# Moving the transposes and the spread products behind other TensorE work in two expert layers

**Profile.** The page is one execution under the profiler, slowest core; times in us unless marked ns, Lnnn a source line. Parts: engine busy times, 40 slices in busy tenths (PEclk is TensorE's granted clock), DMA queues, the critical chain, the costliest instruction groups (busy, mean ns, idle before and its releaser), DMA issues.

```text
span 202.3 us, 3039 instructions
## 1 busy us (share of the span) xinstructions
PE 189.9 (94%) x1105; PEld 90.4 (45%) x1113; DVE 122.9 (61%) x342; ACT 124.9 (62%) x206; POOL 42.6 (21%) x60
## 2 busy tenths in 40 slices
PE   7999799889999999899999999999999998699994
PEld 2564222246977866423222346533225496242321
DVE  1358678995750543682824534487575688668565
ACT  2443888646245571876577570497786684588773
POOL 7851100000000000200995000020750022020570
DMA  6999500000000000000000000000000000000001
GB/s 206 369 410 404 209 3 2 0 0 3 0 5 0 0 0 3 0 3 2 0 0 0 0 3 0 0 0 0 0 5 2 0 0 5 0 0 0 0 3 52
DMA packets 3087, 8.54 MB, mean 42 GB/s; under 512 B 520, under 2 KB 1040, under 8 KB 2944
## 3 DMA queue, kind: packets, MB, share of 16 engines
q1 hardware_dynamic: 2736, 7.73, 10.1%
q0 software_dynamic: 192, 0.48, 0.7%
q10 hardware_dynamic: 144, 0.13, 0.3%
HBM read 8.08 MB, written 0.26 MB: 41 GB/s over the span
## 4 chain that ended last, share of the span: by engine, by line
PE 75%; DVE 12%; ACT 5%; issue 3%; POOL 2%; POOLq 1%; DVEq 0%; ACTq 0%
PE bank L413 16%; PE banks L364 8%; PE banks L295 7%; PE banks L365 6%; PE banks L590 6%; PE bank L306 4%; PE banks L348 4%; PE bank L300 3%; POOL total L1452 2%; PE banks L538 2%; PE bank L375 2%; PE bank L660 2%; PE bank L520 2%; ACT hidden L770 2%; PE banks L551 1%
## 5 line engine op out<-in xcount | busy, mean ns | idle before, releaser
L770 ACT ACTIVATE hidden<-banks,pack_l 128x1024 f32<-128x1024 f32 x40 | 44.4, 1113 | 17.0 <-PE banks L365 16.9
L413 PE MATMUL bank<-hidden,w 128*64 128x512 f32 (+1 forms) x160 | 41.4, 596 | 1.5 <-ACT hidden L770 1.5
L295 PE MATMUL banks<-idle_work 128*128 128x512 bf16 x99 | 27.0, 407 | 2.0 <-DVE idle_work L1053 1.2
L364 PE MATMUL banks<-split_x,w_hi 128*128 128x512 f16 x64 | 24.6, 384 | 0.0
L365 PE MATMUL banks<-split_x,w_lo 128*128 128x512 f16 x64 | 24.3, 379 | 0.0
L1443 POOL CAST split_x<-normed 64x256 f16<-64x256 f32 x8 | 3.9, 494 | 96.2 <-DVE normed L935 91.9
L733 ACT ACTIVATE squares<-bank 128x256 f32<-128x256 f32 x18 | 6.9, 383 | 24.1 <-PE bank L300 22.8
L1452 POOL TENSOR_TENSOR total<-total,term 128x512 f32<-128x512 f32 x12 | 17.1, 1424 | 1.9 <-DVE term L1030 1.3
L295 PEld LDWEIGHTS banks<-idle_work 128*128 128x128 bf16 x106 | 10.4, 103 | 14.5 <-issue 4.8
L364 PEld LDWEIGHTS banks<-split_x,w_hi 128*128 128x128 f16 x64 | 6.2, 97 | 23.2 <-issue 14.2
L413 PEld LDWEIGHTS bank<-hidden,w 128*64 128x64 f32 x160 | 7.9, 134 | 18.8 <-issue 16.5
(11 more groups left out here) (310 smaller groups left out, 322.6 us busy)
## 6 DMA issues: line engine op xcount, KB each, us to landing
w_stage<-in_w SPq DMA_DIRECT2D x3, 512.0 KB, 13.6
w_stage<-in_w SPq DMA_DIRECT2D x1, 1024.0 KB, 9.6
conv<-in_conv SPq DMA_DIRECT2D x1, 800.0 KB, 8.1
w<-in_w SPq DMA_DIRECT2D x3, 256.0 KB, 13.8
w<-in_w SPq DMA_DIRECT2D x1, 512.0 KB, 10.4
toeplitz<-in_toeplitz SPq DMA_DIRECT2D x1, 512.0 KB, 11.2
gauss<-in_gauss SPq DMA_DIRECT2D x1, 512.0 KB, 12.7
pack_l<-in_pack_l SPq DMA_DIRECT2D x1, 469.0 KB, 11.9
```

The lines of the kernel that those rows point to most:

```text
L295: mm(out, idle_work[:, 0:128], idle_work[:, 0:cols], start=True, stop=True)
L364: mm(out, w1_hi[l][:, at:at + 128], split_x[h][:, :], start=True, stop=False)
L413: last = mm(out[64 * h:64 * h + 64, cut], w2[l][:, (f * NE + e) * CH:(f * NE + e + 1) * CH], hidden[v % 3][:, h * 512 + cut.start:h * 512 ...
L770: act(hidden[u % 3][:, :], both[u % 2][:, :], ACT.Gelu, bias=P(f"l{l}", "e_b1")[:, e * fc + f:e * fc + f + 1]).then_inc(S["moe_gelu"], 1)
```

**Starting point.**

- median of 3 runs: 204.16 us (203.76 to 204.27)
- profiled execution, its own time: 204.11 us
- span of its trace: 202.3 us
- TensorE matmul busy: 189.9 us (94%)
- ScalarE busy: 124.9 us (62%)
- VectorE busy: 122.9 us (61%)
- GpSimd busy: 42.6 us (21%)
- granted TensorE clock: 1.00
- chain that ended last: PE 75%, DVE 12%, ACT 5%, issue 3%, POOL 2%

**Computes.**

```python
logits = norm(x) @ gate_w + gate_b              # 1024 tokens, 8 experts
p = softmax(logits)
w_dense = the two largest p of each token, at their experts, 0 elsewhere
h = gelu(norm(x) @ W1[e] + b1[e], exact)        # 64 -> 128, each e
y[e] = h @ W2[e] + b2[e]                        # 128 -> 64
out = x + sum over e of w_dense[:, e] * y[e]
```

**Change tried.** Only the order of TensorE's program in layers 2 and 3 changes. Layer 1, where `fc` is 2, keeps its order. The transposes move from the end of unit 3 to between the up and the down product of unit 4, and the three spread pairs move from ahead of the down product of their unit to behind it.

```diff
                     for p in range(NE // 2 - 1):
-                        if pair_at(p) == u and (fc > 1) == after_down:
+                        if pair_at(p) == u and after_down:
                             wide_pair(p)
...
+                def transposes():
+
+                    pe.wait_ge(S["route_parts"], l)
+                    for i in range(TILES):
+                        last = tr(bank[7][0:112, :].bitcast(BF16)[:, i * 128:(i + 1) * 128],
+                                  parts[:, i * 112:(i + 1) * 112], ident16[:, :])
+                    last.then_inc(S["route_transposed"], 1)
...
-                    wides(u, False)
+                    if l and fc == 1 and u == TRANSPOSE_AT + 1:
+                        transposes()
                     if u:
                         down(u - 1)
                     wides(u, True)
-                    if l and u == TRANSPOSE_AT + (fc > 1):
-                        pe.wait_ge(S["route_parts"], l)
-                        for i in range(TILES):
-                            last = tr(bank[7][0:112, :].bitcast(BF16)[:, i * 128:(i + 1) * 128],
-                                      parts[:, i * 112:(i + 1) * 112], ident16[:, :])
-                        last.then_inc(S["route_transposed"], 1)
+                    if l and fc > 1 and u == TRANSPOSE_AT + 1:
+                        transposes()
```

**Effect.** The edit cost 1.0% of the run time.

| | before | after |
|---|---|---|
| time, median of 4 runs | 203.96 us (203.74 to 204.27) | 205.99 us (205.77 to 206.17) |
| span of the profiled execution | 202.3 us | 204.4 us |
| TensorE busy | 189.9 us | 191.0 us |
| GpSimd busy | 42.6 us | 42.6 us |

The kernel became slower: the ratio is 1.0104, with a 95% interval of 1.0081 to 1.0128, so about 2.0 us. The time before is now the median of four runs, 203.96 us; the 204.16 us given further up is the median of the first three. The ratios of the experiments further down are taken against 203.92 us, the median of 13 runs of the kernel before.

The account below looks back on a forecast made before the run. The prediction took GpSimd's serial sums, started by the first spread pair, to release each layer's tail, with TensorE back to back. A start 1.0 us later in two layers adds 2.0 us, 204.16 to 206.1 us, range 205.5 to 206.6.

Parts of the forecast that it names:

- TensorE is back to back, so moving work between its units gains nothing, and the 0.83 us ahead of the transposes is the weight loader's: Second half of an expert layer: reordering TensorE's products saves none of its time; 0.83 us lies under a running down product.
- all units start when they did: TensorE in the expert layers: the units after the change start at their old times.
- The first spread pair comes 1.0 us late, and so does GpSimd: First spread pair, behind a down product of 1.08 us: about 1.0 us later, with VectorE's terms and GpSimd's start.
- GpSimd's sums run without a pause, so the late start passes to the tail: GpSimd's running sum, 1.27 + 5.34 us: its last sum releases the layer's tail, which ends 1.0 us later.
- Nothing behind the layer absorbs it, so it counts twice, 2.0 us: Ends of layers 2 and 3, dependency chains into next norm and output: 2 x 1.0 = 2.0 us, 204.16 to 206.1 us.
- A hole of 0.75 us opens ahead of the spread of expert 6 and would alone be worth 1.5 us: TensorE in unit 6, waiting for expert 4's term: overlaps GpSimd's longer delay; alone, with quicker GpSimd sums, 205.7 us.
- VectorE's slack ahead of the tail: VectorE before the tail's first addition: 0.27 us of idling noted; the hole's 1.5 us lets none of its delay be absorbed.
- If the 0.83 us were true idle time, two layers would win 1.6 us: TensorE ahead of the transposes: counter-case, also needing slack in the tail, 202.5 us; faster by over 0.3% had chance 0.03.

**Why the prediction was right.**

**The main cause.** Putting the spread products of experts 0 and 1 behind a down product of 1.01 us started them 0.95 us later in layers 2 and 3. The terms that VectorE makes from them (expert outputs times spread weights), and GpSimd's five back-to-back sums of these terms, 1.35 us each, start to start, moved by the same time, and VectorE begins a layer's last steps only when the fifth sum is there: that step came 0.93 us later (18.17 instead of 17.24 us after the layer's first up product). Each layer took 0.94 to 0.96 us longer, 1.90 us in all, of a measured 203.96 to 205.99 us. Two runs show it from both sides. The change also opened a hole in TensorE's work: the spread of expert 6 now waits 0.78 us for the term of expert 4. With the spreads of experts 4 and 5 alone put back ahead of their down product, TensorE's wait shrank to 0.41 us, but each layer still took 21.62 us (21.61 us in the changed kernel) and VectorE waited 0.79 us for GpSimd instead of 0.41; the kernel took 206.16 us. With GpSimd's fifth sum then cut to 8 of its 512 columns, which leaves most of the term of expert 4 out of the result, and nothing else changed, each layer took 20.93 us, 0.69 us less, and the kernel 204.15 us. Of these last 2.0 us, 1.38 us are the layers'; the rest is not the sum's, for the trace with the full sum also has a fall of TensorE's clock, 1.04 us in a mixer, and reached layer 2 0.30 us earlier. No run moved the first spread pair alone: that it is the pair which counts is read from the trace, where each later sum starts 1.35 us after the one before, with no wait.

Point by point:

- *TensorE is back to back, so moving work between its units gains nothing, and the 0.83 us ahead of the transposes is the weight loader's.* Right to 0.07 us as to the transposes and up to the up product of expert 6. After the change the next up product starts 10.61 us into the layer, before 10.66 us. With the transposes left in their old place and the spreads moved, each layer took 21.68 instead of 21.61 us, so moving the transposes behind an up product is worth 0.07 us. What the prediction drew from it, that all units start when they did, does not hold for the last one: the up product of expert 7 came 0.79 us late, behind the hole that the prediction itself expected. The row that says "PEld idle 0.83, ended by DVE" is no bubble: the matmuls of the down product ran through it, from 139.26 us to the transposes' start at 140.29 us. The Trainium skill (TensorE: Matmul & The Clock Gate, "Step-by-step: what each phase is for") says that loads of weights may be pulled ahead of matmuls in flight while the matmuls stay in program order. The trace agrees: in the changed kernel the transposes' weight loads begin at 141.10 us, in the very moment in which the last matmul of the up product starts, and their matmuls at 141.31 us.
- *The first spread pair comes 1.0 us late, and so does GpSimd.* Right: 0.95 us. The down product is 1.01 us, and the 0.07 us of the transposes come off.
- *GpSimd's sums run without a pause, so the late start passes to the tail.* Right: 5.31 us for four sums, before 5.34 us. The Trainium skill (GPSIMD Engine Reference, "Elementwise — side-by-side cycle accounting") has a two-input f32 addition 1.96 times as long on GpSimd as on VectorE at 2,048 columns; at this kernel's 512 the rows agree roughly, 1.27 against 0.69 us, 1.84 times. It is GpSimd that paces the sum here: the first four terms come in pairs 2.30 us apart (143.07 and 145.37 us), and GpSimd takes 2 x 1.35 = 2.70 us for two.
- *Nothing behind the layer absorbs it, so it counts twice, 2.0 us.* Right, and a little large: 0.94 us in layer 2 and 0.96 us in layer 3, 1.90 us together, and the mixer between them, from layer 2's last addition to layer 3's first up product, is 26.18 us before and 26.19 us after. That the medians lie 2.03 us apart, closer to the forecast than the layers do, is luck: between the two profiled executions 0.17 us arose ahead of layer 2, where nothing was changed.
- *A hole of 0.75 us opens ahead of the spread of expert 6 and would alone be worth 1.5 us.* The hole is there and overlaps with GpSimd's delay, as said, but two sizes were off. For the hole the prediction added 0.42 us from the spread pair to its terms and 0.64 us for the term of expert 4, less the 0.32 us that the pair takes. The term took 0.69 us, and the spread began 0.05 us behind its end, so that from pair to spread it was 148.41 - 147.25 = 1.16 us, and TensorE lost 0.84 us against back-to-back work (the row's 0.78 us of idle time counts from the modelled end of a matmul). And the prediction put VectorE's slack ahead of the tail at nothing, where it was 0.16 us. With only the spreads of experts 4 and 5 moved behind their down product, GpSimd started on time, VectorE's term of expert 5 came 0.85 us late, each layer took 0.69 to 0.72 us more, 1.41 us together, and the kernel 205.38 us. So 1.5 us came near by luck: the two errors partly cancel.
- *If the 0.83 us were true idle time, two layers would win 1.6 us.* They won 0.07 us each, far less than the spreads lost.

VectorE's slack is smaller than it looks. The kernel before shows 0.27 us of idle time of VectorE ahead of the first step of the tail:

```profile
148.48 0.68 DVE L1030 TENSOR_TENSOR rest<-sq_sim,bank 128x512 f32<-128x512 f32 x1
```

That step began at 149.43 us, 0.95 us after this term of expert 5. With only the spreads of experts 4 and 5 moved, where nothing else held VectorE, it still began 0.79 us after the term (148.31 to 149.10 us), though the term takes 0.68: a dependent step is 0.11 us behind the end of the one it reads. So the true slack before was 0.95 - 0.79 = 0.16 us, not 0.27, and 0.85 - 0.16 = 0.69 us is what that run measured in layer 2. The same 0.11 us, taken off VectorE's wait of 0.79 us for the full fifth sum, leaves 0.68 us; cutting that sum gave 0.69 us.

What stays open: with the transposes in their old place the median was 206.50 us, 0.5 us above the changed kernel, while the layers in the trace are longer by only 0.14 us together. The intervals overlap, and no run was made to tell chance from cause there. The clock's fall, described in the last section, has no known cause either.

**What to carry to other kernels.**

Where an engine runs without a pause, as TensorE did here in the second half of an expert layer, a new order of its own work gains it next to nothing (0.07 us a layer), but its order sets when others can start. Before work is moved behind something on the busiest engine, follow its result: here a product of 0.3 us fed a serial chain of 6.7 us on a slow engine whose end released the layer's tail, and one down product of delay at the head came out at the tail undiminished. Serve the head of the longest chain first, and test for it by shortening the last link, not by counting the busy engine's gaps; and measure how far a dependent step lies behind the one it reads when nothing else holds it (0.11 us here on VectorE), and take that off an idle figure before calling it slack. Compare the lengths of the changed stages as well as whole times: two whole times here agreed although their stages did not.

**What the runs showed of the hardware.**

TensorE's granted clock was 1.00 throughout in the profiled executions before and after, 2.4 GHz of its two levels (1.2 and 2.4 GHz). In those of the kernel with the spreads of experts 4 and 5 alone put back ahead of their down product, and of the one with only these spreads moved, it fell near the end of layer 3's mixer. TensorE alone, in the first of these, by stretches: start:end us, length, busy us (matmuls), granted clock, DMA share, GB/s.

```profile
173.00:174.00 1.00, 0.67 (x2) 1.00 0.00 0
174.00:175.00 1.00, 0.12 (x1) 1.00 0.00 0
175.00:176.00 1.00, 1.00 (x4) 0.76 0.00 0
176.00:177.00 1.00, 1.00 (x4) 0.50 0.00 0
```

It fell in the microsecond after one in which TensorE was busy for 0.12 us, and stood at 0.50, the 1.2 GHz level, in the next. In the changed kernel's trace the same matmuls with the same pauses (0.78 and 0.99 us) ran at 1.00, with a microsecond of 0.11 us busy time among them:

```profile
175.00:176.00 1.00, 0.11 (x1) 1.00 0.00 0
176.00:177.00 1.00, 1.00 (x4) 1.00 0.00 0
177.00:178.00 1.00, 0.94 (x5) 1.00 0.00 0
```

That mixer took 27.23 and 27.24 us in the two executions in which the clock fell and 26.18 or 26.19 us in the other four, so the fall costs 1.05 us. Both executions had reached layer 2 earlier than the changed kernel's, by 1.0 and 1.2 us (first up product at 131.34 and 131.17 us, not 132.36), so their spans alone would have hidden the fall, and the layer lengths are the safer measure of the change. What made the clock fall in one trace and not in the other is not shown.
